# A recommendation tower on one core: four MLP batches in place of five, halved table loads, and a new order of steps

### What does this kernel compute?

```python
e = stack([tbl_f[ids[:, f]] for f in range(26)], axis=1)          # 512 x 26 x 128
combined = concatenate([dense[:, None, :], e], axis=1)            # 512 x 27 x 128
inter = einsum('bfd,bgd->bfg', combined, combined)[:, TRIU_I, TRIU_J]   # 351 pairs
h = concatenate([dense, inter, dense], axis=1)                    # 512 x 607
h = maximum(h @ W_top1 + b_top1, 0)                               # 512
h = maximum(h @ W_top2 + b_top2, 0)                               # 256
y = h @ W_top3
```

### Which lines change?

The 64-wide fourth and fifth MLP batches become one batch of 128, so `hidden1`, `hidden2` and `output` of the batch ahead of the last are gone and the last `finish` is 128 wide instead of 64. Tables 2 and 3 come in halves, as table 1 did, loaded and split in turn, and the third look-up starts each half as it is ready. `ident`, table 4, the last two loads of ids and `dense_sb` change places in the queue: the last ids and `dense_sb` now follow table 5. There are 13 warm-up matmuls instead of 8, row group 0 is turned after look-up 1 and group 1 after look-up 2, and a Gram unit is one step instead of four pieces. `dense` of batches 0 and 1 stands ahead of the first Gram unit; `hidden2` of batch 2 stands ahead of Gram units 6 and 7, and between these and `finish` stand only `pairs`, `output`, `pick` and `last_dense`.

```diff
-BATCHES = [(0, P), (P, P), (2 * P, P), (3 * P, HALF), (3 * P + HALF, HALF)]
+BATCHES = [(t * P, P) for t in range(TILES)]
...
-    LOW_AT = (7, 7)
-    WARM_UPS = 8
+    HALVED = (1, 2, 3)
+    WARM_UPS = 13
...
-            return [(0, w // 2), (w // 2, w)] if k == 1 else [(0, w)]
+            return [(0, w // 2), (w // 2, w)] if k in HALVED else [(0, w)]
...
+        PARTS = [(k, i) for k in range(2) for i in range(len(parts(k)))]
+        PARTS += [(2, 0), (3, 0), (2, 1), (3, 1)] + [(k, 0) for k in range(4, K)]
+        SPLIT = {part: n + 1 for n, part in enumerate(PARTS)}
...
-        EARLY = [[], [], [0], [1, 2], [3, 4], [5, 6]]
-        DENSE_AFTER = 2
-        GRAM_PIECES = 4
+        EARLY = [[], [0], [1], [2], [3, 4], [5, 6]]
+        DENSE_AFTER = 3
+        GRAM_PIECES = 1
...
-        STEPS = rows_until(8) + gram_pieces(0, 0, 3) + rows_until(9) + gram_pieces(0, 3, 4) + gram_pieces(1, 0, 1)
-        STEPS += rows_until(10) + gram_pieces(1, 1, 4) + gram_pieces(2, 0, 1) + [("pairs", 0)]
-        STEPS += gram_pieces(2, 1, 3) + [("dense", 0)] + gram_pieces(2, 3, 4) + [("pairs", 1)] + rows_until(11)
-        STEPS += gram_pieces(3, 0, 1) + hidden1_pieces(0, 0, 1) + [("dense", 1)] + gram_pieces(3, 1, 2)
-        STEPS += hidden1_pieces(0, 1, 2) + rows_until(12) + gram_pieces(3, 2, 4) + [("pairs", 2)]
-        STEPS += gram_pieces(4, 0, 1) + hidden1_pieces(0, 2, 4) + gram_pieces(4, 1, 4)
-        STEPS += [("pairs", 3), ("hidden2", 0)] + gram_pieces(5, 0, 1) + hidden1_pieces(1, 0, 2) + rows_until(13)
-        STEPS += hidden1_pieces(1, 2, 4) + gram_pieces(5, 1, 2) + [("output", 0)] + gram_pieces(5, 2, 4)
-        STEPS += [("dense", 2), ("pairs", 4), ("hidden2", 1), ("pairs", 5)] + rows_until(14) + [("output", 1)]
-        STEPS += hidden1_pieces(2, 0, 2) + [("dense", 3)] + hidden1_pieces(2, 2, 3) + rows_until(16)
-        STEPS += hidden1_pieces(2, 3, 4) + gram_pieces(6, 0, 4) + gram_pieces(7, 0, 2)
-        STEPS += [("hidden2", 2), ("pairs", 6)] + gram_pieces(7, 2, 4) + hidden1_pieces(3, 0, 1) + [("output", 2)]
-        STEPS += hidden1_pieces(3, 1, 2) + [("pick", 7)] + hidden1_pieces(3, 2, 4)
-        STEPS += [("last_dense", 4), ("hidden2", 3), ("pairs", 7), ("output", 3), ("finish", 4)]
+        STEPS = [("dense", 0), ("dense", 1)] + gram_pieces(0, 0, 1) + gram_pieces(1, 0, 1) + rows_until(8)
+        STEPS += gram_pieces(2, 0, 1) + [("pairs", 0), ("pairs", 1)] + gram_pieces(3, 0, 1) + rows_until(9)
+        STEPS += hidden1_pieces(0, 0, 2) + [("pairs", 2)] + rows_until(10) + hidden1_pieces(0, 2, 3)
+        STEPS += [("pairs", 3)] + rows_until(11) + hidden1_pieces(0, 3, 4) + hidden1_pieces(1, 0, 2)
+        STEPS += [("hidden2", 0)] + hidden1_pieces(1, 2, 3) + rows_until(12) + hidden1_pieces(1, 3, 4)
+        STEPS += [("output", 0)] + gram_pieces(4, 0, 1) + gram_pieces(5, 0, 1)
+        STEPS += [("hidden2", 1), ("dense", 2), ("output", 1), ("pairs", 4), ("pairs", 5)] + rows_until(14)
+        STEPS += hidden1_pieces(2, 0, 4) + rows_until(15) + [("hidden2", 2)] + rows_until(16)
+        STEPS += gram_pieces(6, 0, 1) + gram_pieces(7, 0, 1)
+        STEPS += [("pairs", 6), ("output", 2), ("pick", 7), ("last_dense", 3), ("pairs", 7), ("finish", 3)]
...
             load_part(1, 1)
+            load_part(2, 0)
             load_ids(2)
-            load_table(2)
-            load_table(3)
+            load_part(3, 0)
             sp.dma_start(ident[:], ident_src).then_inc(const_in, 16)
-            sp.dma_start(dense_sb[:], dense.rearrange("(t p) d -> p t d", p=P)).then_inc(dense_in, 16)
+            load_part(2, 1)
+            load_part(3, 1)
+            load_table(4)
             load_ids(3)
-            load_table(4)
-            load_ids(4)
             for k in range(RAWS, K):
 
-                sp.wait_ge(lo_done, PARTS_BEFORE[k - RAWS + 1])
+                sp.wait_ge(lo_done, last_split(k - RAWS))
                 load_table(k)
-
-
-            sp.wait_ge(lo_done, PARTS_BEFORE[K - RAWS + 2])
+                if k == RAWS:
+                    load_ids(4)
+                    sp.dma_start(dense_sb[:], dense.rearrange("(t p) d -> p t d", p=P)).then_inc(dense_in, 16)
+
+
+            sp.wait_ge(lo_done, last_split(K - RAWS + 1))
...
-                pe.wait_ge(lo_done, PARTS_BEFORE[k1])
+                starts = [w0 // D for w0, w1 in parts(k0)]
                 for c in range(chunks(k0)):
+                    if c in starts:
+                        pe.wait_ge(lo_done, SPLIT[k1 - 1, starts.index(c)])
...
+            for n in EARLY[1]:
+                copy_group(n)
             act_one_hots(2, 0, ACT_CHUNKS[2])
+            split_high(2, 1, 2)
+            split_high(3, 1, 2)
...
-            one_hots(2, 0, 2)
             split_low(3, 0, 1)
-            done = 2
-            for u in range(2, N_LOOKS):
-                for k, c in zip(range(*LOOKS[u + 1]) if u + 1 < N_LOOKS else (), LOW_AT):
-                    one_hots(u, done, c)
+            one_hots(2, 0, 3)
+            split_low(2, 1, 2)
+            split_low(3, 1, 2)
+            one_hots(2, 3, DVE_CHUNKS[2])
+            for u in range(3, N_LOOKS):
+                for k in range(*LOOKS[u]):
                     split_low(k, 0, 1)
-                    done = c
-                one_hots(u, done, DVE_CHUNKS[u])
-                done = 0
+                one_hots(u, 0, DVE_CHUNKS[u])
```

More of the change, by code:

```diff
@@ L136, in dlrm_tower @@
         first_in = sem("first_in")
-        part_in = [sem(f"part_in{i}") for i in range(len(FIRST_PARTS) + 2)]
+        part_in = [sem(f"part_in{i}") for i in range(len(FIRST_PARTS) + 2 * len(HALVED))]
         table_in = [sem(f"table_in{k}") for k in range(K)]
@@ L187, in dlrm_tower, with last_split @@
         LOOK_COPIES = LAST_PAIR + 2
-        PARTS_BEFORE = [sum(len(parts(i)) for i in range(k)) for k in range(K + 1)]
+        PARTS = [(k, i) for k in range(2) for i in range(len(parts(k)))]
+        PARTS += [(2, 0), (3, 0), (2, 1), (3, 1)] + [(k, 0) for k in range(4, K)]
+        SPLIT = {part: n + 1 for n, part in enumerate(PARTS)}
+        def last_split(k):
+            return max(SPLIT[k, i] for i in range(len(parts(k))))
         def ids_of(k0, k1):
@@ L275, in dlrm_tower @@
         JOB = {job: i for i, job in enumerate(JOBS)}
-        wide_ps = [mlp_ps[:, last_q % 2, 0:HALF], gram_a[:, 0:HALF], gram_a[:, 4 * P:4 * P + HALF],
-                   turn_ps[:, (JOB["pairs", last_u] + 1) % 2, 0:HALF]]
+        wide_ps = [mlp_ps[:, last_q % 2, 0:P], gram_a[:, 0:P], gram_a[:, 4 * P:5 * P],
+                   turn_ps[:, (JOB["pairs", last_u] + 1) % 2, 0:P]]
         def own_row(q, c):
-            return pairs[0:CHUNK, q % 2, c, 0:HALF].rearrange("p (j s e) -> p j s e", j=2, e=2)
+            return pairs[0:CHUNK, q % 2, c, P - HALF:P].rearrange("p (j s e) -> p j s e", j=2, e=2)
         last_places = [turn_ps[0:CHUNK, JOB["pairs", last_u] % 2, 0:P], gram_b[0:CHUNK, 0:P], gram_b[0:CHUNK, 4 * P:5 * P]]
@@ L303, in load_part @@
                 w0, w1 = parts(k)[i]
-                landed = first_in if (k, i) == (0, 0) else part_in[PARTS_BEFORE[k] + i]
+                landed = first_in if (k, i) == (0, 0) else part_in[SPLIT[k, i] - 1]
                 sp.dma_start(raw[0:SPREAD, k, w0:w1], source(k)[0:SPREAD, w0:w1]).then_inc(landed, 16)
+                if k >= 2:
+                    sp.dma_start(raw[SPREAD:TP_ROWS, k, w0:w1],
+                                 source(k)[SPREAD:TP_ROWS, w0:w1]).then_inc(landed, 16)
             def load_table(k):
@@ L340, in _ @@
             sp.dma_start(wd[:], w_dense.rearrange("(a p) n -> p a n", p=P)).then_inc(weights_in, 16)
-            sp.wait_ge(lo_done, PARTS_BEFORE[K - RAWS + 3])
+            sp.wait_ge(lo_done, last_split(K - RAWS + 2))
             sp.dma_start(w2_sb[:], w2.rearrange("(k p) n -> p k n", p=P)).then_inc(weights_in, 16)
@@ L421, in look_up @@
                     for i, (w0, w1) in enumerate(parts(1)):
-                        pe.wait_ge(lo_done, PARTS_BEFORE[1] + i + 1)
+                        pe.wait_ge(lo_done, SPLIT[1, i])
                         for c in range(w0 // D, w1 // D):
@@ L521, in finish @@
                         k = CHUNK + 1 if c == 0 else CHUNK
-                        last = nc.tensor.matmul(wide_ps[m], wp[0:k, c, m * P:(m + 1) * P], pairs[0:k, q % 2, c, 0:HALF],
+                        last = nc.tensor.matmul(wide_ps[m], wp[0:k, c, m * P:(m + 1) * P], pairs[0:k, q % 2, c, :],
                                                 start=False, stop=(c == CHUNKS - 1))
@@ L532, in finish @@
                         w = w2_sb[:, k, :].rearrange("p (q m) -> p m q", m=H2 // P)[:, m, :]
-                        last = nc.tensor.matmul(gram_b[:, m * 4 * P:m * 4 * P + HALF], w, h1[:, k * P:k * P + HALF],
+                        last = nc.tensor.matmul(gram_b[:, m * 4 * P:m * 4 * P + P], w, h1[:, k * P:(k + 1) * P],
                                                 start=(k == 0), stop=(k == H1_PIECES - 1))
@@ L542, in finish @@
```

(10 more changed lines are left out.)

### What does the profiler show before the change?

How to read it: one execution, slowest core, us unless ns; L and a number is a source line. 1 busy time by engine, 2 the same in 40 slices (tenths; PEclk the granted TensorE clock), 3 DMA queues, 4 the chain that set the end, 5 groups by cost and what they waited for, 6 DMA issues and landing times.

```text
span 115.6 us, 2498 instructions
## 1 busy us (share of the span) xinstructions
PE 106.2 (92%) x1044; PEld 89.8 (78%) x1044; DVE 63.6 (55%) x92; ACT 52.4 (45%) x80; POOL 67.3 (58%) x69
## 2 busy tenths in 40 slices
PE   5689982999899999999699999999999999999992
PEld 2167652788688888888589898999989989989891
DVE  5398979662996999950008780665154014361010
ACT  4085859506999999920743130312203240220311
POOL 3777777787778777777777777777674000000000
PEclk9999999599999999999999999999999999999999
DMA  2799999999998995211122121122122000000000
GB/s 48 222 243 262 242 261 272 293 257 258 256 245 202 248 305 173 61 44 47 45 72 52 45 69 50 45 69 50 45 62 57 0 0 6 0 6 0 0 0 1
DMA packets 7119, 13.34 MB, mean 115 GB/s; under 512 B 2097, under 2 KB 3729, under 8 KB 7108
## 3 DMA queue, kind: packets, MB, share of 16 engines
q1 hardware_dynamic: 4772, 8.84, 29.9%
q0 software_dynamic: 2048, 4.20, 14.4%
q10 hardware_dynamic: 288, 0.14, 0.6%
HBM read 13.17 MB, written 0.00 MB: 114 GB/s over the span
## 4 chain that ended last, share of the span: by engine, by line
PE 69%; DMA 18%; ACT 5%; SPq 3%; issue 2%; DVE 1%; ACTq 0%; DVEq 0%
DMA raw<-in_tbl 18%; PE gram_b L401 14%; PE mlp_ps L496 10%; PE gram_b L455 7%; PE gram_a L455 7%; PE mlp_ps L508 7%; PE gram_a L401 6%; PE turn_ps L385 5%; PE mlp_ps L484 3%; PE turn_ps L468 3%; PE mlp_ps L563 2%; ACT hi L630 2%; ACT feat L612 2%; PE gram_b L533 1%; SPq L305 1%
## 5 line engine op out<-in xcount | busy, mean ns | idle before, releaser
L359 POOL DMA_INDIRECT rows<-in_tbl,idx x64 | 66.4, 1037 | 20.5 <-issue 18.9
L772 DVE TENSOR_SCALAR hot<-ids_rep,rownum 125x1024 fp32r<-125x1024 int16 (+1 forms) x44 | 26.5, 661 | 2.8 <-DMA ids_rep<-in_ids_small 1.8
L401 PE MATMUL gram_b<-hot,hi 125*128 125x512 f32 x45 | 18.3, 424 | 2.2 <-ACT hi L630 1.4
L401 PE MATMUL gram_b<-hot,lo 125*128 125x512 f32 x45 | 17.6, 407 | 0.0
L630 ACT CAST hi<-raw 125x1024 fp32r<-125x1024 f32 (+4 forms) x13 | 11.7, 904 | 11.0 <-DMA raw<-in_tbl 11.0
L612 ACT COPY feat<-turn_ps 128x512 f32<-128x512 f32 x16 | 11.1, 727 | 11.2 <-PE turn_ps L385 11.1
L758 DVE TENSOR_TENSOR lo<-raw,hi 125x1024 fp32r<-125x1024 f32 (+4 forms) x13 | 13.3, 1033 | 5.0 <-ACT hi L630 5.0
L401 PE MATMUL gram_a<-hot,hi 125*128 125x512 f32 x28 | 12.1, 432 | 2.6 <-DVE lo L758 2.6
L401 PEld LDWEIGHTS gram_b<-hot,hi 125*128 125x128 f32 x45 | 8.9, 199 | 6.0 <-ACT hi L630 2.3
L496 PE MATMUL mlp_ps<-pairs,raw 117*128 117x128 f32 (+3 forms) x96 | 13.0, 282 | 0.0
L496 PEld LDWEIGHTS mlp_ps<-pairs,raw 117*128 117x128 f32 (+1 forms) x96 | 11.5, 191 | 0.7 <-issue 0.4
(11 more groups left out here) (72 smaller groups left out, 129.8 us busy)
## 6 DMA issues: line engine op xcount, KB each, us to landing
raw<-in_tbl SPq DMA_DIRECT2D x6, 448.0 KB
raw<-in_tbl SPq DMA_DIRECT2D x2, 560.0 KB
rows<-in_tbl,idx POOLq DMA_INDIRECT x64, 6.4
raw<-in_w_pairs SPq DMA_DIRECT2D x1, 702.0 KB
raw<-in_tbl SPq DMA_DIRECT2D x2, 280.0 KB, 5.9
ids_rep<-in_ids_small SPq DMA_DIRECT2D x2, 256.0 KB, 9.0
ids_rep<-in_ids_small SPq DMA_DIRECT2D x1, 512.0 KB, 13.9
raw<-in_w_dense SPq DMA_DIRECT2D x1, 512.0 KB
```

The costliest lines, as they stand in the source:

```text
L359: nc.gpsimd.indirect_dma_start(rows[:, t % ROW_TILES, f, :], None, tables[tab][:, :], bass.IndirectOffsetOnAxis(ap=idx[:, t, tab:tab + 1]. ...
L401: return nc.tensor.matmul(look_banks(k // 2)[:, k % 2 * B:(k % 2 + 1) * B], part[:, k % SPLITS, c * D:(c + 1) * D], columns, start=first, ...
L772: nc.vector.tensor_scalar(hot[:, n % HOTS, 0:(k1 - k0) * B], ids_of(k0, k1), rownum[0:TP_ROWS, col:col + 1], None, ALU.is_equal).then_inc( ...
```

### What were the times without the change?

| what | value |
|---|---|
| time, median of 3 (range) | 117.84 us (117.32 to 118.87) |
| profiled execution: time, span | 117.45 us, 115.6 us |
| TensorE matmuls (PE) busy | 106.2 us, 92% |
| VectorE (DVE) / ScalarE (ACT) / GpSimd (POOL) busy | 63.6 / 52.4 / 67.3 us |
| L401, look-up products | 18.3 + 17.6 + 12.1 + 11.9 us |
| L496, `hidden1` products | 13.0 us in 96 records, four batches |
| L359, 64 gathers on GpSimd | 66.4 us busy, 20.5 us idle, 18.9 of it "issue" |
| L781, first transposition of a Gram unit | 1083 ns each |

### What did the forecast say?

TensorE bounds the kernel behind the first 30 us, gathers pace the last tile: Gram unit 6 at 91.7, last pairs 98.2, plus 9.2 gives span 107.4, time 109.6, with stalls 110.2 us; 8 in 10 between 108.4 and 113.2.

### Did it help?

New time over old: 0.9311, so faster.

The kernel after took 111.09 us (median of 10, 109.16 to 111.47) against 118.54 us for the kernel before in the same comparison (median of 10, 117.32 to 120.55): ratio 0.9311, 95% interval 0.9234 to 0.9389, so faster. Measured again beside the last experiment it took 110.74 us against 118.71: ratio 0.9378, interval 0.9326 to 0.9431. The ratios go by the faster executions of each kernel, so they are not the quotients of these medians (0.937 and 0.933). The profiled execution took 111.05 us with a span of 109.2 us.

A forecast was written before the change was run, and what follows sets the result against it.

The forecast's parts named there:

- The batch removed saves some 6 us: TensorE: the removed batch's `dense` (about 1 us), `hidden1` (3) and `hidden2` (1.95) go, some 6 us in all.
- the wider finish gives 1 back: Last products at the end of the kernel: 128 columns instead of 64 cost about 1 us more.
- Look-up 2 begins at about 17 us and runs without a dip: Front: halved tables 2 and 3 let look-up 2 begin at about 17 us instead of 19.5, without the clock dip.
- Table 5 lands 3 us earlier, look-up 3 starts near 27 us, and everything behind it moves 3 us: Front: with 768 KB fewer ahead, table 5 lands about 3 us earlier; look-up 3 and TensorE's later work move 3 us.
- `dense` 0 and 1 fill the wait behind the look-ups: TensorE behind the look-ups: `dense` of batches 0 and 1 fills a wait of 1 to 2 us.
- The gathers pace Gram unit 6, at 91.7 us: Last tile: gather issued at 87.5 us, landing 2.5 later, turn and copy 1.7; unit 6 not before about 91.7.
- From Gram unit 6 to the end 15.7 us: Tail: from unit 6 at 91.7 us, last pairs turn at about 98.2, and the span ends at 107.4.
- The term that was too large: Tail from the last pairs' turning to the span's end: about 9.2 us with 128 columns, against 8.0 before.
- the 0.6 us added for stalls: Whole kernel: some stalls in the new order raise the time from about 109.6 to 110.2 us.
- the forecast added 2.2: From span to time: a span of 107.4 us was taken to give a time of about 109.6.

The follow-up runs named there:

- the last experiment: The kernel before with the new batches, whole Gram units and new order of steps, its old front kept, run once more: 112.1 us, ratio to before 0.9487.

### Why was the prediction right in its time and wrong in part of its reasons?

The forecast was 110.2 us with a range of 108.4 to 113.2; the new kernel took 111.09 and, measured again, 110.74 us, the old one 118.54 and 118.71. **The main cause is the MLP batch of 64 that is gone.** With the five batches put back into the new kernel it took 115.37 us, 4.3 more than the 111.09 of the new kernel, timed on another occasion; with the batches alone changed the old kernel fell from 118.05 to 113.47 us, by 4.6. The products of the batch stood in TensorE's list between the last Gram units and the last pairs, where nothing else was to be had: from Gram unit 6 to the end it took 20.55 us before and 14.89 after. The new order of steps takes another 1.7 us from that stretch, as `hidden2` of batch 2 (2.1 us) moves ahead of it, and gives 0.4 back between the last look-up and Gram unit 6: some 1.3 us by the profiles. The new front, all that stands ahead of the last look-up, is worth roughly 1.4 us (112.1 us with the old front against 110.74). These make 7.0 to 7.3 of the 7.5 to 8.0 us between the medians of the two kernels.

- *The batch removed saves some 6 us, and the wider finish gives 1 back.* The saving was right, the give-back half of that. `dense` 0.84, `hidden1` 2.83, `hidden2` 1.94 and `output` 0.38 us are 6.0 us of products, and the net was 4.3 to 4.6. From its first `hidden1` product to its last copy the finish took 6.14 us, against 5.66 with 64 columns, so some 0.5 us. Much of the rest went into waits that the batch had filled (0.34 us for VectorE ahead of `hidden2`, about 0.3 us ahead of the last `hidden1`).
- *Look-up 2 begins at about 17 us and runs without a dip.* The first half was right (17.35), the second failed. ScalarE's list has the copy of row group 0 and a one-hot ahead of the casts of the second halves, so look-up 2 stopped after three of its eight chunks for 2.76 us. With these casts put first in that list the stall was gone and look-up 3 started at 26.23 us.
- *Table 5 lands 3 us earlier, look-up 3 starts near 27 us, and everything behind it moves 3 us.* The load did (cast at 23.67 instead of 26.89), the look-up didn't: 29.70 against 30.09. This is the step that failed, and twice over. Even with the stall taken away, 3.5 us at look-up 3 (some 1.5 of them a dip of the clock that was gone as well) were 2.6 at look-up 4 and 1.9 at Gram unit 6, since look-ups 3 and 4 then waited 0.75 and 0.90 us for one-hots that VectorE made behind the tables of these look-ups (ScalarE was idle 2.89 us for table 6). The 768 KB taken out of table 5's way stand ahead of table 6 now, which therefore has no less ahead of it than before.
- *`dense` 0 and 1 fill the wait behind the look-ups.* Right: the 1 to 2 us are gone, and `dense` runs there from 56.22 to 58.01. Further on, though, new waits of 0.85 and 0.88 us for copies of row groups stand ahead of Gram units 2 and 6.
- *The gathers pace Gram unit 6, at 91.7 us.* Failed. The last gather starts at 88.36 us, 0.9 later than before, and lands 2.5 us later, near 90.9; TensorE, still in `hidden2` of batch 2 until 93.01, turned the group when it came to it, with no wait for a gather in the trace. Gram unit 6 started at 94.31 because TensorE's own list was no shorter up to there: look-up 5 to Gram unit 6 is 48.0 us, against 48.4 before, in spite of the batch's `dense` that is gone, as `hidden2` of batch 2, which the forecast did not count there, moved in. The floor is real all the same, and was near: with the casts put first TensorE came to the group at 90.95, as it landed, and Gram unit 6 started at 92.40, so the gathers would hold back a faster list.
- *From Gram unit 6 to the end 15.7 us.* Measured 14.9. VectorE's two units, one behind the other, were counted rightly: to the first transposition of the last pairs it took 6.6 us, 6.5 forecast. The term that was too large is the one behind it, 8.25 us instead of 9.2: against the 8.0 of the kernel before, the wider products and the waits added only 0.3.

That the time came out near is in part luck, for the errors had opposite signs: Gram unit 6 came 2.6 us later than forecast, the tail was 0.8 us shorter, the 0.6 us added for stalls covered some of the rest, and the time was 1.85 us above the span where the forecast added 2.2. Together they leave the 0.85 us by which the profiled 111.05 us lie above 110.2.

Behind the wait of 2.76 us the granted clock was 0.83 over 20 to 30 us in one profile of the kernel after and 1.00 in another, with 1.6 us between their spans. The dip had products start 0.43 us apart instead of 0.23. The Trainium skill, "TensorE: Matmul & The Clock Gate", Part 1, states that TensorE's clock has a state at 1.2 and one at 2.4 GHz, and that the number of slow products with which a kernel starts differs between its runs. On the two states the rows agree: beside single products at a start or a change, they show spacings of 0.43 and 0.23 us and nothing between, and the granted clock over 24 to 27 us was 0.50, half of full speed, in the slower profile. That executions differ shows here in the middle of a kernel too.

What stays open: how the 1.4 us of the new front divide between the halved loads, the order of the queue, the earlier row groups and the five extra warm-ups was not tried, and the order of steps was never run alone, with old batches and old front.

### What carries over to other kernels?

Cut a span at a few landmarks that every variant has, such as the start of the last look-up and of the last pair of Gram units: stages that agree within 0.1 us between variants tell at once which part a change reached, where the whole time only tells that it did. A load split in halves helps only if every engine's list takes the second half up when it lands; look at what stands ahead of it in the list of the engine that converts it. And before a resource is called the pace-setter of a late stage, look for an engine waiting on it there; a transfer that lands just before it is wanted sets nothing, though it may be the next limit.

### What did the runs show of the hardware that was not expected?

One and the same wait of TensorE, 2.76 us long at the same place of the same kernel, was followed by slow products in one profiled execution (seven of about 0.63 us, the granted clock 0.83 over 20 to 30 us) and by none in another (0.39 us, clock 1.00). Shorter waits at the start of the same look-up differed as well: with the old front, behind the new batches and the new order, a wait of 2.06 us was followed by products of 0.63 us, while with the batches alone changed one of 2.09 us was followed by products of 0.39 us. The 1.6 us between the two spans are more than what moving the casts forward in ScalarE's list was worth against the better of the two (0.3 us), so the price of such a wait can't be read from a single trace. Nor is the dip all of the scatter: one execution of the same kernel took 111.67 us with a mean granted clock of 1.00.
